# DLRM tower on one core: the gathers' ids move to ScalarE's queue, table halves go first on SyncE's, ScalarE's early one-hots and high parts change places

### What is the reference?

```python
e = stack([tbl_f[ids[:, f]] for f in range(26)], axis=1)      # 512 x 26 x 128, f32
combined = concatenate([dense[:, None, :], e], axis=1)        # 512 x 27 x 128
z = concatenate([dense, einsum('bnd,bmd->bnm', combined, combined)[:, triu_i, triu_j]], axis=1)
h = concatenate([z, dense], axis=1)                           # 512 x 607
h = maximum(h @ W_top1 + b_top1, 0)                           # 607 -> 512
h = maximum(h @ W_top2 + b_top2, 0)                           # 512 -> 256
y = h @ W_top3                                                # 256 -> 1
```

### What does the change do?

`ids_i` leaves SyncE's queue and is issued on ScalarE's, behind the first broadcast ids. SyncE's queue then begins with the table halves. ScalarE makes both one-hots of the first pair ahead of the high parts of tables 2 and 3, and those high parts are made in halves, in the order (2, first), (3, first), (2, second), (3, second). The waits of VectorE and TensorE for high parts are counted from a list of that order.

```diff
+    IN_HALVES = 4
+    highs = [(s, i) for p in range(IN_HALVES // 2) for i in range(HALVES) for s in (2 * p, 2 * p + 1)]
+    highs += [(s, None) for s in range(IN_HALVES, S)]
+    hi_at = {u: n + 1 for n, u in enumerate(highs)}
...
-            sp.dma_start(ids_i[:], ids.rearrange("(p t) f -> p t f", t=T)).then_inc(ids_landed, 16)
...
             def low_part(s, i):
-                if s < 2:
-                    dve.wait_ge(hi_ready, i * HALVES // PARTS[s] * 2 + s + 1)
+                if s < IN_HALVES:
+                    dve.wait_ge(hi_ready, hi_at[s, i * HALVES // PARTS[s]])
                 elif i == 0:
-                    dve.wait_ge(hi_ready, s + 3)
+                    dve.wait_ge(hi_ready, hi_at[s, None])
...
             load_hot_ids(act, 0)
+            act.dma_start(ids_i[:], ids.rearrange("(p t) f -> p t f", t=T)).then_inc(ids_landed, 16)
...
             squared(0, c=C - 2)
             hot_last(0, c=C - 2)
-            high_part(2)
             squared(0)
             hot_last(0)
-            high_part(3)
+            for i in range(HALVES):
+                for s in (2, 3):
+                    act.wait_ge(table_landed[s], 16)
+                    nc.scalar.activation(table_hi[:, s, i * half:(i + 1) * half, :], table[:, s, i * half:(i + 1) * half, :],
+                                         ACT.Copy).then_inc(hi_ready, 1)
...
-                if s < 2 and c % (C // HALVES) == 0:
-                    pe.wait_ge(hi_ready, c * HALVES // C * 2 + s + 1)
-                elif c == 0 and not h:
-                    pe.wait_ge(hi_ready, s + 3)
+                if s < IN_HALVES and c % (C // HALVES) == 0:
+                    pe.wait_ge(hi_ready, hi_at[s, c * HALVES // C])
+                elif c == 0 and not h and s >= IN_HALVES:
+                    pe.wait_ge(hi_ready, hi_at[s, None])
```

### Where does the old version spend its time?

How to read it: one execution, slowest core, us unless ns; L and a number is a source line. 1 busy time by engine, 2 the same in 40 slices (tenths; PEclk the granted TensorE clock), 3 DMA queues, 4 the chain that set the end, 5 groups by cost and what they waited for, 6 DMA issues and landing times.

```text
span 105.5 us, 3587 instructions
## 1 busy us (share of the span) xinstructions
PE 99.8 (95%) x1568; PEld 88.3 (84%) x1568; DVE 64.5 (61%) x129; ACT 42.9 (41%) x70; POOL 58.8 (56%) x63
## 2 busy tenths in 40 slices
PE   4968999999999999999999999999999998989992
PEld 4945688878888889999999999998989977988890
DVE  1059999999999998997284212833253742222442
ACT  5059998987928918999121121010100010100000
POOL 3177877777777787778777777777771000000000
PEclk9999999999999999999999999999999999999999
DMA  1999999983864996211112752642144300152000
GB/s 40 246 384 329 363 391 377 328 315 110 272 222 87 398 384 221 62 37 47 53 56 54 221 117 61 208 126 62 51 136 138 68 6 0 23 157 68 0 0 1
DMA packets 8241, 16.41 MB, mean 155 GB/s; under 512 B 4257, under 2 KB 4257, under 8 KB 7970
## 3 DMA queue, kind: packets, MB, share of 16 engines
q1 hardware_dynamic: 5776, 11.35, 31.4%
q0 software_dynamic: 1792, 3.67, 12.5%
q10 hardware_dynamic: 658, 1.16, 3.4%
HBM read 14.41 MB, written 1.77 MB: 153 GB/s over the span
## 4 chain that ended last, share of the span: by engine, by line
PE 83%; DMA 10%; DVE 2%; issue 1%; ACTq 1%; SPq 1%; ACT 1%
PE gram L622 16%; PE acc L600 11%; PE turned L600 11%; PE acc L602 11%; PE turned L602 10%; PE acc L652 6%; PE acc L663 6%; DMA table<-in_hot 5%; PE turned L583 3%; PE gram L583 3%; PE acc L633 2%; DMA scratch<-gram_s 2%; DMA pairs<-scratch 2%; PE acc L669 2%; PE turned L652 2%; PE gram L652 1%
## 5 line engine op out<-in xcount | busy, mean ns | idle before, releaser
L343 POOL DMA_INDIRECT rows<-in_tbl,ids_i x56 | 58.0, 1035 | 20.2 <-issue 16.8
L365 DVE TENSOR_SCALAR one_hot<-ids_bc,row_of 128x512 fp32r<-128x512 int16 (+1 forms) x55 | 33.1, 631 | 5.0 <-DMA ids_bc<-in_hot_ids 4.1
L600 PE MATMUL turned<-one_hot,table_hi 128*128 128x512 f32 (+1 forms) x64 | 21.3, 352 | 1.2 <-ACT table_hi L499 0.8
L600 PE MATMUL acc<-one_hot,table_hi 128*128 128x512 f32 (+1 forms) x64 | 20.8, 345 | 0.0
L602 PE MATMUL turned<-one_hot,table_lo 128*128 128x512 f32 (+1 forms) x64 | 20.6, 340 | 0.0
L602 PE MATMUL acc<-one_hot,table_lo 128*128 128x512 f32 (+1 forms) x64 | 20.3, 336 | 0.0
L622 PE MATMUL gram<-vecs_t 128*27 128x27 f32 x1024 | 17.1, 227 | 0.5 <-issue 0.5
L377 DVE TENSOR_TENSOR table_lo<-table,table_hi 128x512 fp32r<-128x512 f32 (+1 forms) x28 | 16.7, 602 | 1.2 <-ACT table_hi L499 0.9
L622 PEld LDWEIGHTS gram<-vecs_t 128*27 128x27 f32 x1024 | 15.8, 150 | 2.0 <-issue 0.6
L553 ACT ACTIVATE gram_s<-gram 128x216 f32<-128x216 f32 x8 | 2.8, 352 | 31.1 <-PE gram L622 27.4
L600 PEld LDWEIGHTS turned<-one_hot,table_hi 128*128 128x128 f32 x64 | 12.1, 189 | 3.8 <-ACT table_hi L499 1.3
(11 more groups left out here) (40 smaller groups left out, 79.0 us busy)
## 6 DMA issues: line engine op xcount, KB each, us to landing
table<-in_hot SPq DMA_DIRECT2D x10, 512.0 KB, 5.5
w<-in_W_top SPq DMA_DIRECT2D x1, 1280.0 KB, 7.7
table<-in_hot SPq DMA_DIRECT2D x4, 256.0 KB, 5.5
ids_bc<-in_hot_ids SPq DMA_DIRECT2D x1, 1024.0 KB, 7.8
rows<-in_tbl,ids_i POOLq DMA_INDIRECT x56, 4.2
scratch<-gram_s SPq DMA_DIRECT2D x8, 108.0 KB, 2.1
scratch<-gram_s ACTq DMA_DIRECT2D x8, 108.0 KB, 2.5
pairs<-scratch SPq DMA_DIRECT2D x4, 156.0 KB
```

Source lines behind the costliest of these rows:

```text
L343: pool.indirect_dma_start(rows[:, t % RINGS, COLD.index(f), :], None, tables[f], bass.IndirectOffsetOnAxis(ap=ids_i[:, t, f:f + 1].bitcast ...
L365: nc.vector.tensor_scalar(two_of_hots(2 * p, c, h), ids_bc[:, 2 * p:2 * p + 2, hot_samples(h)], row_of[:, c:c + 1], None, ALU.is_equal).th ...
L600: nc.tensor.matmul(hot_bank(s, h), table_hi[:, s % SPLITS, c, :], picked, start=(c == 0), stop=False)
```

### How fast was the old version?

| | before |
|---|---|
| time, median of 3 runs (lowest to highest) | 107.13 us (106.82 to 107.31) |
| the profiled execution: its time / its span | 107.33 us / 105.5 us |
| TensorE (PE) busy | 99.8 us, 95% of the span |
| VectorE (DVE) / ScalarE (ACT) / GpSimd (POOL) busy | 61% / 41% / 56% |
| chain that ended last, by engine | PE 83%, DMA 10%, DVE 2%, ACT 1% |
| of it the first transfer, `table<-in_hot` | 5% |
| granted TensorE clock | full in all 40 slices |
| mean DMA rate over the span | 155 GB/s |

### What happened to the run time?

Slower: a run takes 2.1% more time than it did.

| | before | after |
|---|---|---|
| median of 5 runs (lowest to highest) | 107.04 us (106.64 to 107.31) | 109.20 us (108.79 to 110.23) |
| ratio after / before, 95% interval | | 1.0206 (1.017 to 1.0242) |
| the profiled execution: time / span | 107.33 / 105.5 us | 110.23 / 108.4 us |
| first gather / last gather starts | 4.84 / 78.65 us | 8.30 / 83.03 us |
| first use of the broadcast ids | 5.50 us | 6.96 us |

The account below looks back on a forecast made before the run. The prediction took TensorE, busy 95% of the span, to bound the kernel. First picks gave 0.35 us, ScalarE's order zero and the gathers about zero: 107.13 - 0.35 = 106.8 us, range 106.3 to 107.4.

Parts of the forecast that it names:

- TensorE bounds the kernel, and what it loses at the start it carries to the end: Whole span: TensorE is busy 95% and hardly waits after its first picks, so 0.35 us gained there reaches the end.
- The ids land perhaps 1 us later: Gathers' start: ids queued behind the broadcast ids land perhaps 1 us later, taking most of 1.5 us; effect about zero.
- the forecast that transfers share engines: Start: transfers share the same DMA engines, so ids must still be moved and an earlier table can delay the broadcast ids.
- The gathers have 1.5 us of slack, read at the last gather and the last transpose: Kernel's end: last gather there near 82.8 us, last transpose starts at 84.3; that 1.5 us mostly absorbs later ids.
- First picks 0.35 us earlier: TensorE's start: table halves issued 0.45 us earlier, gain at most 0.87 us, 0.35 us taken off the first picks.
- The warning: Start: a table that starts earlier can delay the broadcast ids; given beside the 0.35 us gain, without its own size.
- ScalarE's new order is worth zero: ScalarE: earlier one-hots and halved high parts of tables 2 and 3 delay nothing TensorE waits for; zero.

### Why was the prediction wrong?

The main cause of the loss is that the gathers start 3.46 us later (8.30 us, before 4.84), because their ids now travel behind the broadcast ids on ScalarE's queue. GpSimd issues 56 gathers one behind another, and the delay stays with them: the rows of the third group of four tables of tile 1 (the second 128 samples) land at 46.36 us instead of 42.68, and TensorE gets to transpose that group 2.45 us late (46.50 us, before 44.05). Holding back the gathers of the kernel before until 9.49 us, with nothing else edited, alone gave 109.55 us, 2.0% over the runs of before beside it; putting the ids issue back on SyncE's queue gave 107.22 us, the time of before within the interval.

- **TensorE bounds the kernel, and what it loses at the start it carries to the end.** Right as a reading of before (95% busy), but it did not hold after: once the gathers were later than their slack, 26% of the chain that ended last was GpSimd's.
- **The ids land perhaps 1 us later.** This is the step that failed. It was set without a sum, and the measured delay is 3.46 us (landed at 8.02 us, before 4.56). The broadcast's 256 KB lie ahead of the ids on the same queue, and the table halves of SyncE's queue are moved beside both. The broadcast's landing before, at 5.40 us and so 0.84 us behind the ids, was the least to start from, and the forecast that transfers share engines should have been put on top of it: the broadcast itself landed 1.46 us later, at 6.86, and the ids 1.16 us behind it (0.84 + 1.46 + 1.16 = 3.46).
- **The gathers have 1.5 us of slack, read at the last gather and the last transpose.** The second failure, in the place and not in the size. A chain of gathers has to be compared with its readers at every group, and the group that waited was not the last: the transposes of tile 1's third group came at 46.50 us right behind the landing at 46.36. The forecast looked only at the transposes from 65.0 us on. The kernel before has 28 more transposes of gathered rows, which come earlier:

```profile
L583 PE MATMUL gram<-ident,rows x28: 270/272/273, 19.5 to 48.4; 128*128 128x128 f32 x28
```

  That the slack at tile 1's third group was about 1.4 us, near the 1.5 us forecast for the end, is luck. It would have covered a delay of 1 us, but not one of 3.46 us. At the end there was more room than forecast (the last gather landed 2.9 us after its issue, not the median 4.2), and after the change TensorE waits for no gathered rows there: the last transposes are not what set the time.
- **First picks 0.35 us earlier.** Wrong in sign. The first pick came at 7.87 us instead of 6.84, since the broadcast ids it needs were used at 6.96 instead of 5.50. The warning was in the forecast (an earlier table can delay the broadcast), but it was counted as a part of 0.45 us, not as more than all of it. TensorE came 1.88 us late to the group before the one that waited, in part by 3.4 us at a granted clock of 0.51. Taking that low clock away gives nothing back: with two more warming products (products without use ahead of the first pick) the clock stayed full, and the kernel took 109.91 us, with TensorE's wait for gathered rows grown from 0.4 to 1.9 us.
- **ScalarE's new order is worth zero.** Right: with the ids back on SyncE's queue and the new order kept, the ratio to before is 0.9992 (0.9957 to 1.0027).

The place in the queue is what makes the ids late: with the ids issued ahead of the broadcast on the same ScalarE queue, and SyncE's queue left as changed, the gathers start at 4.41 us and the kernel takes 107.20 us, ratio 1.0006. So it is not ScalarE's queue that costs, but the place behind the broadcast.

The Trainium skill, in "DMA: Bandwidth & Descriptors", section "Issuing engines are not separate DMA queues", says that transfers started by different engines run on the same 16 DMA engines and interleave. The trace agrees that they interleave: between 2.0 and 2.5 us 30 packets of the table half and 26 of the broadcast started side by side. Its section "Queues, rings and completion order" says that on each DMA engine the descriptors of one ring are consumed in order. The packet starts fit it: the first ids packet started at 4.74 us behind the broadcast, and at 1.97 us when issued ahead of it.

How the loss would divide if the gathers came in time and the broadcast stayed late was not tried. In the execution with the low clock TensorE was 1.88 us late without the gathers, so most of the loss might have stayed there (an estimate). What the runs show is that late gathers are enough for the loss, and that the ids' place in the queue brings it about; they do not show that late picks with a low clock would have been free.

### What carries over to other kernels?

A small transfer that starts a long serial chain on another engine goes ahead of a large one on its queue: 52 KB ahead of 256 KB or behind it made 2% of this kernel. When a change delays a chain, compare it with its readers at every point where they meet, not only at the last, and price the delay by what stands ahead of it in the queue. Where two losses overlap, taking away one of them shows little; delay one of them alone in the kernel before, as with the held gathers here, and its price is plain.

### What did the runs show of the hardware?

- The order of two transfers on ScalarE's queue changed more than their own landings. With the 52 KB of ids ahead of the broadcast rather than behind it, the ids landed 3.88 us earlier (4.14 instead of 8.02), and the broadcast that was then second came earlier as well (used at 6.33 instead of 6.96), as did table 0's half (4.05 instead of 6.76).
- After the change the DMA engines were busy and yet slow for a while. The stretches of the kernel after, with the busy share of the DMA engines and the GB/s at the end of the line:

```profile
4.00:5.00 1.00, 1.00 (x6) 1.00 (x6) 0.00 (x0) 0.00 (x0) 0.00 (x0) 1.00 0.86 175
5.00:6.00 1.00, 1.00 (x7) 1.00 (x6) 0.00 (x0) 0.00 (x0) 0.00 (x0) 1.00 0.89 254
```

  The kernel before moved 322 and 354 GB/s in the same two. Why the packets took longer there (broadcast packets 0.19 to 0.25 us in the medians of the half microseconds between 4.0 and 5.5 us, 0.084 us at the start) is open.
- TensorE's clock fell to 0.51 at 10.0 us although the engine was busy 1.83 of the 2 us before, after an idle 1.01 us ahead of the first pick. The kernel before had 0.82 us idle and 1.63 of 2 us busy there, and kept 1.00; with two more warming products and 0.99 us idle the clock stayed at 1.00 too.
